# Pairwise dots of features: a group's store in two transfers, two more loads in parts

### What is the reference?

```python
dot = jnp.einsum('bnd,bmd->bnm', x, x)     # x: (16384, 32, 128)
iu, ju = jnp.triu_indices(32, k=1)
flat = dot[:, iu, ju]                      # (16384, 496)
```

### What was edited?

Each group of 14 units is stored by two transfers, one of partitions 0 to 63 and one of 64 to 127, issued one behind the other by ScalarE; the semaphore counts double. Loads 59 and 60 come in two transfers of one unit each, as load 61 already did.

```diff
-PARTED_LOADS = [0, 1, LOADS - 2]
+PARTED_LOADS = [0, 1, LOADS - 4, LOADS - 3, LOADS - 2]
...
+STORES = 2
+STORED = STORES * 16
+ROWS = PARTITIONS // STORES
...
                 wait_packed(units + UNITS_PER_GROUP)
-                rows = packed[:, buffer, :, :].rearrange("p n c -> p (n c)")
-                act.dma_start(group_out, rows).then_inc(stored[buffer], 16)
+                for half in range(STORES):
+                    some = slice(half * ROWS, (half + 1) * ROWS)
+                    rows = packed[some, buffer, :, :].rearrange("p n c -> p (n c)")
+                    act.dma_start(group_out[some], rows).then_inc(stored[buffer], 16)
...
-                act.sem_inc(stored[b], 16)
+                act.sem_inc(stored[b], STORED)
...
-                    act.wait_ge(stored[buffer], turn * 16 + 16)
+                    act.wait_ge(stored[buffer], turn * STORED + STORED)
...
-            act.wait_ge(stored[0], GROUP_TURNS * 16 + 16)
+            act.wait_ge(stored[0], GROUP_TURNS * STORED + STORED)
...
-                sp.wait_ge(stored[b], (GROUPS + PACKS - 1 - b) // PACKS * 16 + 16)
+                sp.wait_ge(stored[b], (GROUPS + PACKS - 1 - b) // PACKS * STORED + STORED)
```

### What did one profiled run look like?

One profiled execution on the slowest core, in us unless ns is written; L12 is line 12 of the kernel. 1 busy time (PEld: TensorE's weight loads), 2 busy tenths in 40 slices (PEclk: granted clock), 3 DMA queues, 4 the chain that ended last, 5 costly groups with the idle time before them and its releaser, 6 DMA issues.

```text
span 709.3 us, 34823 instructions
## 1 busy us (share of the span) xinstructions
PE 544.7 (77%) x16384; PEld 537.2 (76%) x16384; DVE 304.7 (43%) x256; ACT 326.6 (46%) x516; POOL 0.2 (0%) x4
## 2 busy tenths in 40 slices
PE   5779867876888668985777779866887677877895
PEld 5779867876788668875777768866887677877895
DVE  1345533552354425443255235452445335523464
ACT  2444534554364525454354325562454336432555
POOL 0000000000000000000000000000000000000000
PEclk9799989998799869999899889996999889978998
DMA  9999999999999999999999999999999999999995
GB/s 377 431 428 437 419 435 440 419 440 421 436 440 434 431 427 440 418 436 441 419 440 434 424 435 440 419 431 444 421 438 433 423 438 438 419 433 440 412 409 238
DMA packets 12107, 301.10 MB, mean 425 GB/s; under 512 B 1344, under 2 KB 1600, under 8 KB 1600
## 3 DMA queue, kind: packets, MB, share of 16 engines
q1 hardware_dynamic: 10512, 268.44, 88.1%
q10 hardware_dynamic: 1584, 32.51, 10.7%
HBM read 268.44 MB, written 32.51 MB: 424 GB/s over the span
## 4 chain that ended last, share of the span: by engine, by line
DMA 69%; PE 28%; issue 1%; ACT 0%; DVE 0%; DVEq 0%
DMA x<-later_x 69%; PE gram L99 28%; DMA x<-first_x 1%; ACT last L138 0%; DVE turned L127 0%; DVEq L124 0%
## 5 line engine op out<-in xcount | busy, mean ns | idle before, releaser
L99 PE MATMUL gram<-x 128*64 128x64 f32 x16384 | 544.7, 235 | 156.3 <-DMA x<-later_x 141.3
L99 PEld LDWEIGHTS gram<-x 128*64 128x64 f32 x16384 | 537.2, 150 | 163.6 <-issue 83.2
L138 ACT COPY packed<-turned 32x496 f32<-32x496 f32 x504 | 316.5, 628 | 371.6 <-DVE turned L127 365.6
L127 DVE STREAM_TRANSPOSE turned<-gram 128x1024 f32<-128x1024 f32 x256 | 304.7, 1228 | 398.8 <-PE gram L99 397.2
L138 ACT ACT_TABLE_LOAD x4 | 5.1, 1283 | 4.3 <-issue 3.1
L138 ACT COPY last<-turned 32x496 f32<-32x496 f32 x8 | 5.0, 627 | 2.4 <-DVE turned L127 2.3
L209 POOL MEMSET const-bfloat16-1.0<- 128x1 bf16 x1 | 0.1, 102 | 0.0
L209 POOL MEMSET const-uint8-127<- 128x1 uint8 x1 | 0.1, 102 | 0.0
L209 POOL MEMSET const-float32-0.0<- 128x1 f32 x1 | 0.1, 99 | 0.2 <-issue 0.2
L209 POOL MEMSET const-float32-1.0<- 128x1 f32 x1 | 0.1, 99 | 0.0
## 6 DMA issues: line engine op xcount, KB each, us to landing
x<-later_x SPq DMA_DIRECT2D x59, 4096.0 KB, 23.3
dots<-packed ACTq DMA_DIRECT2D x9, 3472.0 KB, 22.5
x<-later_x SPq DMA_DIRECT2D x6, 2048.0 KB, 20.9
x<-first_x SPq DMA_DIRECT2D x4, 1024.0 KB, 7.8
x<-later_x SPq DMA_DIRECT2D x4, 1024.0 KB, 15.7
last_dots<-last ACTq DMA_DIRECT2D x2, 248.0 KB, 5.4
```

The costliest lines, as they stand in the source:

```text
L99: done = nc.tensor.matmul(own, x[:, b, cols], x[:, b, cols], start=True, stop=True)
L127: nc.vector.transpose(rows, squares).then_inc(squares_turned, 1)
L138: done = nc.scalar.copy(to, after[:, :, 0:RUN])
```

### How long did it take before?

| What | Value |
|---|---|
| time, median of 3 runs | 710.45 us (710.33 to 712.32) |
| the profiled execution's own time | 711.09 us |
| its span in the trace | 709.3 us |
| busy: TensorE matmul / VectorE / ScalarE | 544.7 / 304.7 / 326.6 us |
| moved | 268.44 MB read, 32.51 MB written, 424 GB/s over the span |
| mean granted TensorE clock | 0.898 of full speed |

### Did it help?

Run time went up by 2.2%.

The changed kernel takes 727.39 us (median of 5 runs, 724.92 to 728.82) against 710.71 us for the kernel before in the same runs: ratio 1.0225, interval 1.0211 to 1.0240. It is slower by about 16.7 us. The profiled execution took 725.79 us, with a span of 724.0 us where the kernel before had 709.3.

The account below looks back on a forecast made before the run. The prediction took transfers to bound the kernel until about 691 us. It counted the store as zero and the parted loads' end as 1.2 us gained: 710.45 - 1.2 = 709.3 us, range 706.5 to 712.5.

Parts of the forecast that it names:

- I count the store as zero: Each group's store: halves leave its bytes alone, and loads and stores both run near 429 GB/s, so 0 us change.
- The extra issue: On ScalarE's queue, which waits most of the time: splitting a group's store adds one issue of about 0.35 us.
- The slower way: Stores: 64 partitions feed sixteen engines less well, 76 us grow by a twentieth, 3.8 us added, about 713 us; slower 0.21.
- The end with parted loads: Kernel's end: TensorE's queue about 3.8 us shorter, but late data leave 1.2 us, ending at 699.8 in place of 701.0.
- That nothing which merely moves a wait of TensorE in the middle shortens the run: Mid-run: loads and stores fill 98.8% of the DMA engines' span, so moving a TensorE wait there gains nothing.

### Why was the prediction wrong?

**The main cause.** The store in halves makes the kernel slower, because each half is read from one half of SBUF's partitions. With the store whole again, the parted loads kept, the kernel took 709.9 us in place of 727.4. With two transfers per group that cover all 128 partitions (seven units each) it took 710.1 us, so the second transfer is free. With two transfers that each read partitions 32 to 95 (which stores half the results twice and leaves the others out) it took 709.8 us, so 64 partitions aren't slow as such; with the writes spread over HBM but the same halves read it stayed at 727.4 us. What slows a store is that each of its transfers reads from the lower 64 partitions alone, or from the upper 64 alone: the last group's store, with no load beside it, moves 222 GB/s in place of 444 in windows of 2 us (198 in place of 414 over the whole store), and a packet takes 2165 ns in place of 1033 (medians).

The Trainium skill (SBUF — State Buffer, section "Door 1: The DMA port swizzle") says that partitions 0 to 63 reach only eight of the sixteen ports and 64 to 127 the other eight, and gives about 218 GB/s as the limit of eight ports and 436 of sixteen. The runs agree, with 198 and 414 GB/s over the last group's store; also with its statement that 0 to 31 reach as many ports as 0 to 63, since with stores in four transfers of 32 partitions the last group's store ran no faster (198 GB/s over the whole store). The ports themselves are in no trace; that partitions 32 to 95, which the rule spreads over all sixteen, ran at 444 GB/s in such windows is the nearest evidence. The same page, section "Can I just issue two DMAs to hit both halves?", says that two transfers to the two halves don't make up for each other; here the two halves together, issued one behind the other, moved at 198 GB/s over the whole store.

**"I count the store as zero": this step failed.** It reasoned that stores and loads both ran near 429 GB/s before and that halves leave the bytes alone. But that rate was measured on transfers of 128 partitions only, and nothing in the profile before told what a transfer of half the partitions does. The term measured +17.5 us (727.39 with halves, 709.89 without). Equal bytes were taken for equal time. The extra issue, put at about 0.35 us, was longer (1.14 us for the two at the end), but that isn't the cause: two transfers of all 128 partitions cost nothing that shows.

**Where those 17.5 us lie.** Halving only the first eight stores cost 9.0 us (718.89 us with the ninth whole), halving the ninth 8.5 us more. The ninth runs with nothing beside it: from first packet to last it took 17.9 us in place of 8.6, and this difference goes straight to the end. The eight earlier ones share the engines with loads, and most of their packets keep the old duration (52 of 1024 took over 1.5 us). Still, their delays count in full, because the DMA engines bound the kernel until the end: with only the first eight halved, the packets of stores and loads took 3.8 and 4.5 us more of all sixteen engines' time than with whole stores, and the span grew by 8.4 us. In the changed kernel too the loads suffer, by about 3.5 us of all engines' time, and several engines fall behind, so the last load is complete at about 704.5 us in place of 697.9.

**The slower way was named, but put too small.** The prediction gave as the strongest way to slower that 64 partitions feed the engines less well, by a twentieth of the stores' 76 us, for 713 us. That is near the mechanism, but what counts is in which half the partitions lie: 64 from the middle feed the engines as well as all 128. The stores' time grew by 12.4 us, a sixth; the last group's store, which is exposed, doubled. The twentieth was a guess that nothing measured before supported, and the range's upper end of 712.5 us left out even the 713 us that it gave.

**The end with parted loads: right in sign, and in size within the noise.** It was said that TensorE's queue of 22.62 us would be cut, but that one lagging DMA engine (its share was 0.04 to 0.08 in the trace, where 0.06 to 0.08 had been read), which lands the last quarter of the last load at 697.9, leaves only 1.2 us of the 3.8. With the parted loads alone TensorE started on that quarter at 697.88 and ended at 699.97, where 699.8 had been forecast. The kernel gained 0.8 us (ratio 0.9985, 0.9975 to 0.9995, which is 0.4 to 1.8 us), where 1.2 us had been forecast. In the changed kernel this gain is buried.

**That nothing which merely moves a wait of TensorE in the middle shortens the run: not tested.** No run moved such a wait alone. The outcome fits: both kernels have nearly the same waits of TensorE for loads (142.5 us after, 141.3 before), and the difference came from the transfers' own time.

### What carries over to other kernels?

Before a store from SBUF is split by partitions, ask which partitions each piece covers, not how many or how many bytes: a piece within the lower or upper 64 ran at about half the rate here when nothing ran beside it, while a piece of the same size from partitions 32 to 95, or all partitions with half the columns, ran at the full rate. To store a tile in pieces, cut its columns. And price a transfer twice: where it hides among others (eight stores, 9.0 us) and where it ends the kernel (one store, 8.5 us).

### What did the hardware show that was not expected?

- The DMA engines' busy share alone doesn't tell the rate: it was 1.08 at 222 GB/s and 1.04 at 444.
- Four stores of 32 partitions were easier on the loads beside them than two of 64 (719.2 us against 727.4), though the last group's store moved at 222 GB/s in both. The cause is open.
- At the end of the kernel before, one of the sixteen DMA engines ran about 6 us behind the others (share 0.04 to 0.08 from 692 to 697; one packet of 8 KB at a time, about 0.31 us each, until 697.5), and that set when the last load was complete. What had delayed it was not looked into.
